# Second norm's rows written to the first norm's buffer and copied to the scatter's rows; maxima sent ahead of the queries' low halves

## The diff under test

`x2_apply` writes to `xn`, the first norm's buffer, instead of `XR`, and waits for the transpose that last read `xn` instead of for the scatter. TensorE turns the second norm's rows out of `xn`. `x2_copy` copies them twice into `XR` (1,024 elements per partition instead of 512); it now waits for the scatter, and stands after the second pair of exponentials. `xn_apply` waits in addition until the second norm's rows were turned and copied. GpSimd takes the second norm's `rsqrt` ahead of the scatter. SyncE sends the maxima of b-1 after the queries' high halves and before their low halves, and the store of `h2` after both.

```diff
--- before.py
+++ after.py
@@ -240,18 +240,22 @@
                 for two in range(2):
                     sp.dma_start(dst[2 * slot + two:P:8, :, 0:S], src[:, two, q, :]).then_inc(s["qk_in"], 16)

-            def spread(b, par):
-                keys, queries = KA[:, b % 3], QA[:, par]
+            def spread_keys(b):
+                keys = KA[:, b % 3]
                 sp.wait_ge(s["hi_ok"], b + 1)
                 await_(sp, "st_ps", 8 * (b - 2))
                 spread_one(keys, 0, qkh, 1)
                 spread_one(keys, 2, qkh, 1)
                 sp.wait_ge(s["lo_ok"], b + 1)
                 spread_one(keys, 1, qkl, 1)
+
+            def spread_queries(b, par, low):
                 await_(sp, "st_ps", 8 * (b - 1))
-                spread_one(queries, 0, qkh, 0)
-                spread_one(queries, 1, qkh, 0)
-                spread_one(queries, 2, qkl, 0)
+                if low:
+                    spread_one(QA[:, par], 2, qkl, 0)
+                else:
+                    spread_one(QA[:, par], 0, qkh, 0)
+                    spread_one(QA[:, par], 1, qkh, 0)

             def move_maxima(b, par):
                 sp.wait_ge(s["mt_ok"], 2 * b + 2)
@@ -283,11 +287,14 @@
                     await_(sp, "h2_out", 32 * (b - 3))
                     load_rows(HR, b - 3, s["hr_in"])
                 if there(b):
-                    spread(b, par)
+                    spread_keys(b)
+                    spread_queries(b, par, 0)
+                if there(b - 1):
+                    move_maxima(b - 1, 1 - par)
+                if there(b):
+                    spread_queries(b, par, 1)
                 if there(b - 3):
                     store_h2(b - 3)
-                if there(b - 1):
-                    move_maxima(b - 1, 1 - par)
                 if there(b + 2) and there(b):
                     await_(sp, "xn_ok", b + 2)
                     load_rows(H, b + 2, s["h_in"])
@@ -392,10 +399,10 @@
                     gates(b - 4)
                 if there(b - 2):
                     select_tail(b - 2)
+                if there(b - 3):
+                    rsqrt(mv2, rs2, nm2, nb2, "2", b - 3)
                 if there(b - 4):
                     scatter(b - 4)
-                if there(b - 3):
-                    rsqrt(mv2, rs2, nm2, nb2, "2", b - 3)


             rounds(pool, one)
@@ -417,15 +424,17 @@
             def xn_apply(b):
                 act.wait_ge(s["rs1_ok"], b + 1)
                 await_(act, "xT_ps", b)
+                await_(act, "x2t_ps", b - 4)
+                await_(act, "x2b_ok", b - 4)
                 for half in range(2):
                     ins = nc.scalar.activation(xn[:, half, :], H[:, half, :], ACT.Identity, bias=nb1[:, half, :], scale=rs1[:, half, :])
                 ins.then_inc(s["xn_ok"], 1)

             def x2_apply(b):
                 act.wait_ge(s["rs2_ok"], b + 1)
-                await_(act, "scattered", 64 * b)
+                await_(act, "xT_ps", min(b + 5, NB))
                 for half in range(2):
-                    ins = nc.scalar.activation(XR[:, half, 0, 0:D], HR[:, half, :], ACT.Identity, bias=nb2[:, half, :], scale=rs2[:, half, :])
+                    ins = nc.scalar.activation(xn[:, half, :], HR[:, half, :], ACT.Identity, bias=nb2[:, half, :], scale=rs2[:, half, :])
                 ins.then_inc(s["x2_ok"], 1)

             def x_high(b, par):
@@ -487,7 +496,9 @@

             def x2_copy(b):
                 act.wait_ge(s["x2_ok"], b + 1)
-                nc.scalar.activation(XR[:, :, 1, 0:D], XR[:, :, 0, 0:D], ACT.Copy).then_inc(s["x2b_ok"], 1)
+                await_(act, "scattered", 64 * b)
+                twice = xn[:, :, :].rearrange("p a (c d) -> p a c d", c=1).to_broadcast([P, 2, 2, D])
+                nc.scalar.activation(XR[:, :, :, 0:D], twice, ACT.Copy).then_inc(s["x2b_ok"], 1)

             def gate_exp(b):
                 act.wait_ge(s["df_ok"], b + 1)
@@ -509,10 +520,11 @@
                     x2_turned(b - 4)
                 if there(b):
                     highs(b)
+                if there(b - 2):
+                    exps(b - 2, 1)
                 if there(b - 4):
                     x2_copy(b - 4)
                 if there(b - 2):
-                    exps(b - 2, 1)
                     exps(b - 2, 2)
                 if there(b - 4):
                     gate_exp(b - 4)
@@ -862,7 +874,7 @@

             def x2_turn(b):
                 pe.wait_ge(s["x2_ok"], b + 1)
-                turn(A7, XR[:, :, 0, 0:D], "x2t_ps")
+                turn(A7, xn, "x2t_ps")

             def logits(b):
                 pe.wait_ge(s["x2t_ok"], b + 1)
```

## The computation

```
h = concat(cls, patches @ W + b, txt)                  # 16 x 165 x 256
h = h + attention(layernorm(h), W_qkv, W_o)            # 16 heads of 16, rope, causal
x = layernorm(h)
gates = top-2 softmax of x @ router_w
out_e = x + (gelu(x @ w1[e] + b1[e]) @ w2[e] + b2[e])  # for each expert e
h = h + sum_e gates[:, e] * (norm(out_e) * gamma[e] + beta[e])
```

## Baseline

| what | value |
|---|---|
| median of 3 runs | 837.14 us |
| profiled execution, its own time | 839.32 us |
| its span on the core | 837.6 us |
| TensorE matmul busy | 607.1 us (72%) |
| VectorE busy | 481.5 us (57%) |
| GpSimd busy | 425.7 us (51%) |
| ScalarE busy | 339.1 us (40%) |

### One profiled run, no edit

The page is one execution under the profiler, slowest core; times in us unless marked ns, Lnnn a source line. Parts: engine busy times, 40 slices in busy tenths (PEclk is TensorE's granted clock), DMA queues, the critical chain, the costliest instruction groups (busy, mean ns, idle before and its releaser), DMA issues. The chain is left out here.

```text
span 837.6 us, 20805 instructions
## 1 busy us (share of the span) xinstructions
PE 607.1 (72%) x7096; PEld 479.3 (57%) x7097; DVE 481.5 (57%) x1271; ACT 339.1 (40%) x734; POOL 425.7 (51%) x512
## 2 busy tenths in 40 slices
PE   6346877787676767778564510399999999999991
PEld 4234555555454544555343310399989899988771
DVE  1246786677675765767464313166666666666762
ACT  1024443335443353433432110275555555555650
POOL 5024345475564755655454440115666666666753
PEclk9657787767678776777586555599999999999996
DMA  6233333233232233332211114602232333222221
GB/s 212 80 83 96 97 99 107 80 90 104 87 114 86 78 94 97 108 87 75 77 43 35 37 34 128 233 15 46 46 51 39 49 50 50 40 40 40 46 29 19
DMA packets 77181, 63.26 MB, mean 76 GB/s; under 512 B 38967, under 2 KB 72200, under 8 KB 76712
## 3 DMA queue, kind: packets, MB, share of 16 engines
q1 hardware_dynamic: 49128, 27.22, 12.3%
q0 software_dynamic: 14224, 11.95, 9.2%
q10 hardware_dynamic: 13744, 22.95, 8.2%
HBM read 36.28 MB, written 17.54 MB: 64 GB/s over the span
## 5 line engine op out<-in xcount | busy, mean ns | idle before, releaser
L1090 PE MATMUL HP<-xh,W1H 128*128 128x256 f16 (+1 forms) x464 | 119.5, 260 | 1.6 <-DVE xl L1241 0.8
L1091 PE MATMUL HP<-xl,W1H 128*128 128x256 f16 (+1 forms) x464 | 118.4, 257 | 0.0
L1092 PE MATMUL HP<-xh,W1L 128*128 128x256 f16 (+1 forms) x464 | 118.4, 257 | 0.0
L1105 PE MATMUL OP<-W2H,hh 128*128 x392 | 106.8, 273 | 0.3 <-issue 0.2
L1107 PE MATMUL OP<-W2H,hl 128*128 x392 | 106.8, 273 | 0.0
L1106 PE MATMUL OP<-W2L,hh 128*128 x392 | 106.8, 273 | 0.0
L374 POOL DMA_INDIRECT slots<-XR,slotu x64 | 81.2, 1269 | 32.3 <-issue 19.3
L1149 ACT ACTIVATE hf<-HP,b1s 128x256 f32<-128x256 f32 (+1 forms) x232 | 88.3, 430 | 22.9 <-PE HP L1092 22.8
L1330 POOL TENSOR_TENSOR xb<-X,b2s 128x512 f32<-128x512 f32 (+1 forms) x29 | 30.1, 1040 | 124.5 <-DVE r L1260 98.3
L1252 DVE TENSOR_TENSOR hl<-hf,hh 128x512 f16<-128x512 f32 (+1 forms) x116 | 72.7, 634 | 28.6 <-ACT hh L1159 28.1
L1342 POOL DMA_INDIRECT out<-y,du x49 | 81.4, 1661 | 13.2 <-issue 11.5
(11 more groups left out here) (196 smaller groups left out, 1658.6 us busy)
## 6 DMA issues: line engine op xcount, KB each, us to landing
stg<-in_w ACTq DMA_DIRECT2D x32, 512.0 KB, 4.7
X<-slots SPq DMA_DIRECT2D x20, 258.0 KB, 2.7
KA<-qkhl SPq DMA_DIRECT2D x96, 41.2 KB
QA<-qkhl SPq DMA_DIRECT2D x96, 41.2 KB
out<-HR SPq DMA_DIRECT2D x16, 128.0 KB
W2L<-in_patch_t SPq DMA_DIRECT2D x6, 288.0 KB, 8.5
H<-in_txt SPq DMA_DIRECT2D x16, 91.0 KB
HR<-in_txt SPq DMA_DIRECT2D x16, 91.0 KB
```

Of the source, the lines that this page charges most:

```text
L1090: mm(out, wh, xh[:, par, k, 0:n], start=(k == 0), stop=False)
L1091: mm(out, wh, xl[:, par, k, 0:n], start=False, stop=False)
L1092: ins = mm(out, wl, xh[:, par, k, 0:n], start=False, stop=(k == KD - 1))
L1105: mm(OP[par][:, half, :], hh[:, par, f, rows], wh, start=(f == 0), stop=False)
```

## Forecast, written ahead of the run

No engine was taken as full: ScalarE's wait for the previous round's scatter closes each round, with TensorE's turned scores the next bound. Saving 2.5 us a round over 15 rounds gives 837 - 37 = 800 us, range 780 to 820 us.

## On the chip

The kernel now needs 5.5% less time.

The kernel after takes 791.89 us (median of 4 runs, 790.74 to 794.53) against 838.31 us before (median of 4). The ratio is 0.9451, with a 95% interval of 0.9418 to 0.9485: 46.4 us faster. The profiled execution's span is 789.2 us (837.6 us before).

What follows compares the result with a forecast made beforehand.

Steps and rivals of the forecast that it cites:

- the second norm no longer waits for the scatter: ScalarE's wait before the second norm's rows: 9.6 us a round, 144.1 us in all; removed, but not all comes back.
- The rsqrt's place: GpSimd: with the rsqrt no longer behind the scatter, the second norm can be written early; no separate size given.
- the new queue order is even: SyncE: maxima sent first help the turned scores, but low halves go out after the maxima of 312.38 us; counted as even.
- The prediction's own fear: Late low halves hold the scores, the later scatter holds copy and first norm; half a microsecond lost in 15 rounds: 845 us.
- 5 us earlier in a round: ScalarE: attention output is there at 316.6 us, so its high half could go some 5 us earlier.
- 2.5 us for the high half of queries and keys: ScalarE: this high half starts near 324 us instead of 326.50 us, 2.5 us a round, 37 us over 15 rounds.
- TensorE's turned scores and the projection behind them: Next bound: scores wait for the maxima, start at 318.56 us; value projection ends at 321.6 us, then about 2.4 us more.
- Off the path: Expert stage unchanged; copying twice as much costs ScalarE a little, off the path that closes the round.

## Afterwards

### Why the prediction was right, and which step failed

The prediction said 800 us (780 to 820) and 37 us saved; it was 791.9 us and 46.4 us.

**The main cause, as forecast: the second norm no longer waits for the scatter.** Before, ScalarE stood idle 144.1 us in 15 rounds until the scatter had landed, and only then wrote the second norm's rows, with the attention output's high half and the exponentials behind it. With the other buffer alone, and the orders of GpSimd and SyncE as before, the kernel took 796.7 us, 38.7 us less than before. With the rsqrt also ahead of the scatter it took 764.2 us, 69.6 us less. That the scatter closed the round of before is shown from the other side too: the rsqrt put ahead of the scatter in the kernel before, and nothing else, made it 45.4 us slower, and the wait for the scatter grew from 144.1 to 183.5 us.

**The rsqrt's place, as forecast.** The prediction said that the rsqrt must not stand behind the scatter either. With the other buffer and the old place, ScalarE waited 107.6 us for it, and moving it was worth 32 us (796.7 to 764.2 us). But beside the new queue order the same move cost 10 us (781.7 to 791.9 us), which no expectation had. With the rsqrt still behind the scatter the second norm waited 104.6 us for it, but VectorE waited only 10.4 us for the rows of the next sequence; with the rsqrt ahead these two waits were 17.3 and 43.0 us. One wait was taken away, and the other took its place.

**The step that failed: "the new queue order is even".** The prediction weighed the maxima against the queries' low halves and called it even. The new order cost 28 us (764.2 us without it, 791.9 us with it). Of these, 12 us came back when the low halves alone were put ahead of the maxima again (780.2 us); the other 16 us go with the store of `h2`, which now stands behind the maxima instead of ahead of them and had no term in the prediction. (Before, SyncE issued the queries, the store, the maxima and the loads of the first norm's rows, in this order, as the diff shows; the description of the kernel before names the store and the maxima the other way round.)

What the prediction had not looked at is what stands last in SyncE's order, before and after: the loads of the first norm's rows. In the new order the low halves and the store go out only behind the maxima, and SyncE, which before went on with them, stands still until the maxima are there. One round of the kernel after shows it, from SyncE's first transfer of queries to its last load of rows:

```profile
239.95 2.46 SPq L241 DMA_DIRECT2D QA<-qkhl  x4
...
243.89 0.55 SPq L263 DMA_DIRECT2D QA<-mT_m  x1
...
249.03 0.28 SPq L237 DMA_DIRECT2D H<-in_txt  x1
```

And one without the new queue order:

```profile
242.69 4.24 SPq L241 DMA_DIRECT2D QA<-qkhl  x6
...
247.93 0.56 SPq L263 DMA_DIRECT2D QA<-mT_m  x1
...
250.89 0.26 SPq L237 DMA_DIRECT2D H<-in_txt  x1
```

SyncE stands still 1.5 us ahead of the maxima (242.41 to 243.89 us), and the last load goes out 9.1 us after the first queries instead of 8.2 us. The rows also landed later: in the full rounds in which VectorE waited for them, its statistics started 4.6 to 8.4 us after the issue of the last load, against 3.9 to 4.5 us without the new order. VectorE takes these statistics between the two reductions of the row maxima, and waited for the rows 43.0 us in all, against 13.7 us. With the loads moved ahead of the queries, into a stretch in which SyncE was idle, that wait fell to 7.0 us and the time to 766.2 us, with the maxima still ahead of the low halves. The late rows are thereby shown as nearly all of the cost; why they landed later, and not only went out later, was not isolated.

The prediction's own fear, that the low halves hold the scores, did come about, but in that last run TensorE's wait for them rose from 52.6 to 96.6 us while the kernel became 26 us faster. Most of that wait cost nothing there; what is left of its price was not measured.

**The size: near the mark in part by luck.** The prediction first read that the attention output's high half could go 5 us earlier in a round. It then cut this to 2.5 us for the high half of queries and keys, by TensorE's turned scores and the projection behind them, and took the rest of the round as unchanged. From the attention output to the high half of queries and keys it was 9.7 us in the mean of ten full rounds before, from 131 to 380 us (7.6 to 11.7 us), 6.6 us after, and 6.5 us without the new queue order. So this step came 3.1 to 3.2 us earlier, near the 2.5 us. But without the new queue order the eleven full rounds became (293.1 - 231.9) / 11 = 5.6 us shorter: some 2.4 us a round came out of the rest of the round, for which the prediction had no term. With the whole change they became 2.9 us shorter; the late rows took that again. Two terms that the prediction didn't have stood against each other, and that they nearly cancelled is luck. The full rounds gave 31.6 us where the prediction counted 27.5 us, and the last four 16.9 us (129.4 to 112.5 us) where it counted 10 us.

**Off the path, as forecast.** The expert stage took 300 us in both. The copy became longer (0.61 to 1.06 us) and now carries the wait for the scatter, 46.3 us over 15 rounds. It stands behind the exponentials, and what it still costs was not tried.

**What was not forecast: the clock.** The same 7,096 matmuls were busy 607.1 us before and 579.8 us after. The first two columns are the stretch and its length; then come the busy times of TensorE's matmuls, its weight loads, VectorE, ScalarE and GpSimd, and behind them the granted clock, the DMA share and GB/s. This is over most of the full rounds of before:

```profile
90.00:410.00 320.00, 226.81 (x3317) 162.32 (x3315) 218.01 (x546) 132.25 (x270) 181.06 (x261) 0.74 0.33 95
```

And of after:

```profile
90.00:364.00 274.00, 196.78 (x3181) 144.49 (x3180) 206.80 (x537) 135.32 (x260) 177.49 (x252) 0.82 0.38 104
```

The mean granted clock rose from 0.74 to 0.82, so TensorE spent more of the stretch at 2.4 GHz and less at 1.2 GHz. The Trainium skill (TensorE: Matmul & The Clock Gate, "What's actually happening") says that the throttled state is the default and that activity releases it; the trace is in keeping with this, but no test of it: TensorE's idle time in the stretch fell from 93 to 77 us, while its busy share, with matmuls that became shorter, stayed at 71 to 72%. The higher clock came with the shorter rounds; what part of the 46 us it gave was not separated.

**What stays open.** Without the rsqrt's move the new queue order helps: 796.7 us without it, 781.7 us with it. Its first full rounds start 4 us earlier and its rounds are 0.7 us shorter, but which of the moved transfers does it was not tried.

### What to carry to other kernels

When a buffer's reader is slow (here a scatter to HBM), let the writer go to another buffer and pay a copy at the place that can wait; then ask what stood behind the wait that is gone, here the rsqrt, and move that too. A queue that issues in order is read to its last entry: a transfer that must wait for its data holds everything that is put behind it, and here, in a shorter round, the last loads became the next wait. Look for the stretch in which the queue is idle and put the load there.

### What the runs showed of the hardware

The rows of the first norm are loaded by four transfers, and in the round shown of the kernel after the statistics could start only 5.1 us after the last was issued (298.92 to 304.02 us); ScalarE issued two loads of expert weights, 512 KB each, at 300.35 and 300.73 us, in between. In the run with the low halves ahead of the maxima the rounds fall into two groups. In four full rounds the first of these weight loads was issued between 0.3 us before and 0.1 us after the last load of rows, and the statistics started 6.9 to 8.4 us after that load. In the other seven it was issued 1.0 to 1.1 us after, and the statistics started 4.9 to 6.2 us after. In the whole change the rounds don't sort as cleanly: with 0.6 to 0.8 us between them it was 4.6 to 8.4 us. The Trainium skill (DMA: Bandwidth & Descriptors, "Issuing engines are not separate DMA queues") says that transfers of different issuing engines run on the same 16 engines and interleave. The trace fits that, but no run moved the weights' loads, so it is not shown that they were what held the rows. GpSimd's issues of the scatter grew from 1,269 to 1,470 ns in the mean (64 of them); why was not tried.
